# Two self-attentions rewritten as one pipeline over steps of four heads

**Profile.** The page is one execution under the profiler, slowest core; times in us unless marked ns, Lnnn a source line. Parts: engine busy times, 40 slices in busy tenths (PEclk is TensorE's granted clock), DMA queues, the critical chain, the costliest instruction groups (busy, mean ns, idle before and its releaser), DMA issues. The chain is left out here.

```text
span 6610.6 us, 118940 instructions
## 1 busy us (share of the span) xinstructions
PE 5132.5 (78%) x40849; PEld 3256.4 (49%) x40849; DVE 4050.2 (61%) x8634; ACT 2639.5 (40%) x3382; POOL 1841.4 (28%) x1602
## 2 busy tenths in 40 slices
PE   4777499999999976227677656999999999998541
PEld 3555355555555545125455434555655555655311
DVE  4555478778778753645444445666666666665448
ACT  1222145555555541212222222555555555554320
POOL 1000000000000012212222213666666666666100
PEclk9777689999999987557788676999999999999765
DMA  1111112212212200334444203443444334432000
GB/s 36 29 29 29 43 40 56 64 43 54 64 44 52 61 4 5 75 70 96 95 95 96 67 1 87 103 105 98 102 102 104 99 101 105 102 101 66 6 0 13
DMA packets 330669, 420.03 MB, mean 64 GB/s; under 512 B 95432, under 2 KB 213072, under 8 KB 328144
## 3 DMA queue, kind: packets, MB, share of 16 engines
q1 hardware_dynamic: 328912, 407.29, 25.7%
q10 hardware_dynamic: 1280, 6.56, 0.4%
HBM read 160.55 MB, written 95.70 MB: 39 GB/s over the span
## 5 line engine op out<-in xcount | busy, mean ns | idle before, releaser
L2682 DVE TENSOR_REDUCE c_maxima<-c_psA 128x1 f32<-128x512 f32 (+1 forms) x3328 | 2075.3, 664 | 724.1 <-PE c_psA L2456 675.6
L2321 ACT ACTIVATE YT<-c_psS 128x1024 f32<-128x1024 f32 (+1 forms) x1664 | 1633.5, 1021 | 1301.1 <-PE c_psS L2482 642.4
L2456 PE MATMUL c_psA<-c_KS,c_QS 96*128 96x512 f32 (+1 forms) x4096 | 1253.5, 394 | 118.4 <-DVE c_KP L2659 51.3
L2237 POOL TENSOR_TENSOR c_sums<-c_sums,YT 128x1024 f32<-128x1024 f32 x448 | 1063.0, 2373 | 93.4 <-POOL c_sums L2237 76.3
L2456 PEld LDWEIGHTS c_psA<-c_KS,c_QS 96*128 96x128 f32 x4096 | 663.2, 192 | 545.8 <-issue 263.4
L2499 PE MATMUL c_psO<-YT,XO 128*32 128x256 f32 (+1 forms) x9984 | 771.2, 389 | 2.2 <-ACT YT L2321 1.8
L2486 PE MATMUL c_psS<-c_QS,c_KS 98*128 98x256 f32 (+1 forms) x3328 | 505.9, 290 | 7.9 <-issue 7.1
L2482 PE MATMUL c_psS<-c_QS,c_KS 98*128 98x512 f32 (+1 forms) x1664 | 496.4, 411 | 6.8 <-issue 6.5
L2486 PEld LDWEIGHTS c_psS<-c_QS,c_KS 98*128 98x128 f32 (+1 forms) x3328 | 443.6, 186 | 85.6 <-issue 42.4
L2499 PEld LDWEIGHTS c_psO<-YT,XO 128*32 128x32 f32 (+1 forms) x9984 | 234.5, 108 | 352.1 <-issue 240.5
L518 POOL TENSOR_TENSOR a_EM<-a_E,later 128x128 f32<-128x128 f32 x512 | 215.0, 455 | 555.7 <-ACT a_E L612 555.7
(11 more groups left out here) (303 smaller groups left out, 7121.0 us busy)
## 6 DMA issues: line engine op xcount, KB each, us to landing
c_KS<-c_KP SPq DMA_DIRECT2D x1536, 64.0 KB, 2.0
c_KS<-c_KP SPq DMA_DIRECT2D x768, 72.1 KB, 2.1
c_KS<-c_k_parts SPq DMA_DIRECT2D x48, 800.5 KB, 10.8
c_k_parts<-c_KP SPq DMA_DIRECT2D x16, 1601.0 KB, 5.6
a_KS<-a_k_parts SPq DMA_DIRECT2D x48, 512.0 KB, 7.2
a_QS<-a_q_parts SPq DMA_DIRECT2D x48, 512.0 KB, 13.5
c_QS<-c_q_parts SPq DMA_DIRECT2D x192, 128.0 KB, 2.6
c_q_parts<-c_QP SPq DMA_DIRECT2D x80, 256.0 KB, 2.0
```

The source lines that it names most:

```text
L2237: nc.gpsimd.tensor_tensor(sums[:, :, :], before, E[:, (k * KT + q) % ER, :, :], ALU.add).then_inc(added, 1)
L2321: nc.scalar.activation(E[0:n, (k * KT + kt) % ER, :, :], psS[0:n, (k * KT + kt) % SR, :, :], ACT.Exp, scale=scale).then_inc(exped, 1)
L2456: ins = mm(psA[:, slot, j * n:j * n + n], QS[0:MAX_AT, slot_q, g if small else 0, hh, qt * P:qt * P + P], KS[0:MAX_AT, slot_k, g if small ...
L2682: nc.vector.tensor_reduce(maxima[:, qt, heads[0]:heads[0] + len(heads), c], src, AX.X, ALU.max).then_inc(free[job[0]], 1)
```

**Old kernel.**

- median of 3 runs: 6612.25 us (6598.54 to 6613.89)
- profiled execution: 6612.28 us, span 6610.6 us
- TensorE matmul busy: 5132.5 us (78%)
- VectorE busy: 4050.2 us (61%)
- ScalarE busy: 2639.5 us (40%)
- GpSimd busy: 1841.4 us (28%)
- granted TensorE clock, whole span: 0.864 of full speed

**Task.**

```python
# layer 0: H, D = 16, 8; masked before the softmax
q, k, v = _heads(x @ Wq + bq), _heads(x @ Wk + bk), _heads(x @ Wv + bv)
att = einsum('bhqd,bhkd->bhqk', q, k) * scale
att = where(tril(ones((T, T))), att, -inf)
y = einsum('bhqk,bhkd->bhqd', softmax(att), v)      # + cross-attention, then @ Wp + bp
...
# layer 1: H, D = 16, 32; masked after the softmax, which runs over all keys
xn, yn = _ln(x, lnx_g, lnx_b), _ln(y, lny_g, lny_b)
q, k, v = einsum('bsc,hcd->bhsd', xn, wq), einsum('btc,hcd->bhtd', yn, wk), einsum('btc,hcd->bhtd', yn, wv)
a = softmax(einsum('bhsd,bhtd->bhst', q, k) * D ** (-0.5))
a = a * mask                                         # mask is 1 where the key is later than the query
x_out = x + einsum('bhst,bhtd->bhsd', a, v) @ li1_w + li1_b
```

**Patch.** Both functions are replaced by one, `self_attention`, with `small` for layer 0. Both stages now use fp32r in two parts. The maxima are computed two steps ahead, and the scores of step s + 1 are issued at the end of step s. Of the two jobs that place the maxima, ScalarE takes one. The projections of queries, keys and values and the output matmul of a batch each stand in another step of the batch (`QUERIES_AT, KEYS_AT, VALUES_AT, OUT_AT = 0, 1, 2, 3`); queries and keys are projected two batches ahead and the output comes one batch behind. GpSimd sums the denominators and normalizes in two halves, and masks a whole tile by one instruction. Layer 0's biases go into the copies out of PSUM, and the output bias into the residual ahead of the loop. The loop turns once for four batches.

```diff
-def attention(nc, r, name, w, *, D, cross, mask, kv_src, resid, dest):
+def self_attention(nc, r, name, w, *, D, kv_src, resid, dest):
...
-    TB = 1 if stepwise else 2
+    TB = 4
...
+    max_jobs = [(0, (0, 1, 2, 3)), (1, (0, 1)), (1, (2, 3))] if small else [(qt, hh) for qt in range(QT) for hh in ((0, 1), (2, 3))]
...
+    QUERIES_AT, KEYS_AT, VALUES_AT, OUT_AT = 0, 1, 2, 3
...
+    SLOTS = 3
...
   GpSimd:
+                def mask(at, kt):
+                    wait_apart(pool, r, exped, SR + KT * at.s + kt + 1)
+                    if kt == 0:
+                        wait_apart(pool, r, pv, at.s + 2)
+                    nc.gpsimd.tensor_tensor(EM[:, kt, :, :], E[:, (at.k * KT + kt) % ER, :, kt * P:kt * P + P],
+                                            later[:, :, :], ALU.mult).then_inc(masked, 1)
...
   ScalarE:
+                def step(t, k, last):
+                    at = At(t, k, last)
+                    if at.next_step:
+                        ring.take()
+                        place_maxima(at.ahead(1), ring.take())
...
+                    act.wait_ge(pv, at.s + 3)
...
+                        nc.scalar.activation(Y[:, at.par, at.g, :], psO[:, 0, :], ACT.Copy).then_inc(y_out, 1)
...
+                    if at.next_step:
+                        exps(at.s + 1, k + 1)
...
   TensorE:
+                def step(t, k, last, value_jobs):
+                    at = At(t, k, last)
+                    if at.next_step:
+                        rows = maxima_rows(at.s + 1)
+                    if at.after_next:
+                        g, slot, fills = at.ahead(2)
+                        if g == 0:
+                            wait_apart(pe, r, stacked[slot], 16 * STACK_DMAS * (fills + 1))
+                    some = max_jobs if at.after_next else []
+                    if small:
+                        weigh_upto_own(at, 0)
+                        score_maxima(at.ahead(2), some)
+                        weigh_upto_own(at, 1)
+                    else:
+                        tile_sums(at, 0)
+                        score_maxima(at.ahead(2), some[0:2])
+                        tile_sums(at, 1)
+                        score_maxima(at.ahead(2), some[2:4])
+                    if at.queries:
+                        wait_apart(pe, r, copied, COPIES * (at.b + 3))
+                        project(wq, xq, at.par)
+                    if at.keys:
+                        project(wk, xk, at.par)
+                    if at.values:
+                        value_jobs = values(1 - at.par)
+                    if at.out:
+                        output(at.b - 1, 1 - at.par)
+                    if not small:
+                        weigh_later(at)
+                    if at.next_step:
+                        for job in rows:
+                            pe.wait_ge(free[job[0]], emptied(job))
+                        score(at.s + 1, at.ahead(1))
...
   VectorE:
+                def step(t, k, last):
+                    at = At(t, k, last)
+                    if at.next_step:
+                        place_maxima(at.ahead(1))
+                    if at.after_next:
+                        take_maxima()
+                    if at.queries:
+                        low(QP, 0, (at.b + 2) * 2 * UQ)
+                    if at.keys:
+                        low(KP, 1, (at.b + 2) * 2 * UQ + UQ)
+                    if at.values:
+                        ring.take(VJ)
+                    if at.after_batch and at.g == 0:
+                        invert(at.b - 1)
+                    if at.after_batch and at.g in (1, 2):
+                        spread_sums(at.b - 1, 2 * (at.g - 1))
+                    if at.out:
+                        output(at.b - 1)
...
-        attention_in_bf16_parts(nc, r, "a0", own, D=8, cross=False, mask="before", kv_src=r.QT, resid=r.X, dest=r.X)
+        self_attention(nc, r, "a0", own, D=8, kv_src=r.QT, resid=r.X, dest=r.X)
...
-                attention(nc, r, "a1", own, D=32, cross=False, mask="after", kv_src=r.YT, resid=r.A, dest=r.XO)
+                self_attention(nc, r, "a1", own, D=32, kv_src=r.YT, resid=r.A, dest=attended)
```

More of the change, by code:

```diff
@@ L246, in attention @@
+    SLOTS = 3
+    PAD = -jobs_of_turn % SLOTS
     ER = 4
     SR = 2
[L248 to L272, removed]
+    SUMS = NG - 1 if small else NG
+    class At:
+        def __init__(self, t, k, last):
+            self.t, self.k, self.last = t, k, last
+            self.s, self.b, self.g = t * LAST + k, t * TB + k // NG, k % NG
+            self.par = k // NG % 2
+            self.next_step = not (last and k >= LAST - 1)
+            self.after_next = not (last and k >= LAST - 2)
+            self.projects = not (last and k // NG + 2 >= TB)
+            self.values = self.g == VALUES_AT and not (last and k // NG + 1 >= TB)
+            self.queries = self.g == QUERIES_AT and self.projects
+            self.keys = self.g == KEYS_AT and self.projects
+            self.stacks = self.g == VALUES_AT and self.projects
+            self.source = self.g == OUT_AT and not (last and k // NG + 3 >= TB)
+            self.after_batch = k >= NG
+            self.out = self.g == OUT_AT and self.after_batch
+        def ahead(self, n):
+            k = self.k + n
+            return k % NG, k // NG % 2, self.t * (TB // 2) + k // NG // 2
@@ L295, in attention @@
[L295 to L302, removed]
+        KP = sb("KP", [P, GU, 2, T], F32R)
@@ L465, in turn, with body @@
+                def body(t, last):
                     ring.turn(t)
-                    for k in range(TB * NG):
+                    for k in range(NG, LAST + (0 if last else NG)):
                         step(t, k, last)
                     if not last:
+                        ring.take(PAD)
                         ring.done()
-                if cross:
-                    load_kv(0)
-                for ui in range(ahead):
-                    ring.take(UJ)
-                    stack(0, ui)
@@ L476, in _ @@
-                values()
-                if cross and not stepwise:
-                    load_kv(1)
-                ring.take(len(max_jobs) + ROW_JOBS)
+                sp.wait_ge(cleared, n_stacks)
+                for u in range(2):
+                    ring.take(UQ)
+                    write_parts(q_parts, QP, q_written, u)
+                    ring.take(UQ)
+                    write_parts(k_parts, KP, k_written, u)
+                    stack(u, u, None)
+                ring.take(VJ + NM + ROW_JOBS + NM + 1)
@@ L480, in _ @@
+                for k in range(NG):
+                    step(0, k, False)
                 with sp.Fori(0, TURNS - 1) as t:
[L481 to L482 removed]
+                    body(t, False)
+                body(TURNS - 1, True)
             @block.gpsimd
             def _(pool):
[L486 to L492 removed]
@@ L567, in _ @@
-                values()
-                if not stepwise:
-                    source(1)
-                ring.take(len(max_jobs) + ROW_JOBS)
+                pool.sem_inc(summed, 1)
+                source(0, 0)
+                source(1, 1)
+                pool.wait_ge(copied, 2 * COPIES)
+                if not small:
+                    for hh in range(HG):
+                        ins = nc.gpsimd.tensor_copy(later[:, hh, :], r.later[:, :])
+                    ins.then_inc(later_made, 1)
+                    pool.wait_ge(later_made, 1)
@@ L571, in _ @@
+                ring.take(4 * UQ)
+                for _ in range(VJ):
+                    job = ring.take()
+                    pool.wait_ge(full[job[0]], filled(job))
+                source(2, 0)
+                pool.wait_ge(copied, 3 * COPIES)
+                ring.take(NM + ROW_JOBS + NM + 1)
+                for k in range(NG):
+                    step(0, k, False)
                 with pool.Fori(0, TURNS - 1) as t:
-                    turn(t, False)
-                turn(TURNS - 1, True)
+                    body(t, False)
@@ new lines, in values_of @@
+                def values_of(slot):
+                    per = KT // VJ
+                    for kt in range(0, KT, per):
+                        job = ring.take()
+                        act.wait_ge(full[job[0]], filled(job))
+                        src = psA[:, job[0], 0:per * VW].rearrange("p (k h d) -> p k h d", k=per, d=D)
+                        out = V[slot][:, kt * H * VC:(kt + per) * H * VC].rearrange("p (k h c) -> p k h c", k=per, c=VC)
+                        nc.scalar.activation(out[:, :, :, 0:D], src, ACT.Copy).then_inc(free[job[0]], 1)
@@ L635, in turn, with body @@
+                def body(t, last):
                     ring.turn(t)
-                    out_before = ring.last()
-                    for k in range(TB * NG):
-                        out_before = step(t, k, last, out_before)
+                    for k in range(NG, LAST + (0 if last else NG)):
+                        step(t, k, last)
                     if not last:
+                        ring.take(PAD)
```

(173 more changed lines are left out.)

1507 lines of the change are left out of this document (319 added, 1188 removed).

**After the run.** Faster: a run takes 9.7% less time than it did.

The changed kernel takes 5968.28 us (median of 4 runs, 5962.49 to 5970.28), the kernel before 6613.07 us beside it (4 runs, 6598.54 to 6617.38): a ratio of 0.9027, with a 95% interval of 0.9011 to 0.9043, or 645 us less.

A forecast was written before the change was run, and what follows sets the result against it. Dependences, with a low clock in the gaps, were taken to bound both self-attentions. Stages of 390 and 495 us save 600 us, with some 10 us more of extras less the bias matmuls: 6010 us, range 5890 to 6140 us.

The forecast's parts named there:

- bound by dependences: Both self-attentions, 643 and 845 us: no engine is full, TensorE busy 479 and 603 us, so dependences bound them.
- the clock low in the gaps: Both self-attentions: idle gaps come with a granted clock of 0.74 and 0.77, against 1.00 in the cross-attention stretch.
- TensorE's work at full clock: Both self-attentions: busy time times granted clock, about 355 us for the first and 464 us for the second.
- the placing within a step: First self-attention, 5.6 us step: TensorE waits for VectorE to place the same step's maxima, two copies in 1.31 us.
- what was left over: First self-attention: beyond four steps of 22.5 us, almost 18 us of a batch go to projections, stacking, normalizing and output.
- 6.1 us a step: First self-attention after the change: the time taken for each step, 390 us in all.
- some 10 us more: Added to the forecast for memsets, bias adding and filling the pipeline, less the bias matmuls that go.
- The matmul work stays nearly the same: Both self-attentions: the change was expected to leave TensorE's matmul work almost as it was.
- VectorE's step: Self-attention loops: three or four reductions and a copy of 0.69 us each, plus batch work, some 4.5 to 5.5 us.
- 7.7 us a step: Second self-attention after the change: the time taken for each step, 495 us in all.
- The way to end slower: Both self-attentions: three-slot ring and in-order waits stall TensorE, clock near 0.75, longer prologues, 6640 us; slower given 0.04.
- The DMA share: Second self-attention: 0.41 over 845 us is 346 us of full engines, below the new time.

**Why the prediction was right, and where it was off.**

The forecast was 6010 us, with a range of 5890 to 6140; 5968 us were measured. It held that the two self-attentions were bound by dependences with the clock low in the gaps, and that a pipeline would bring both close to TensorE's work at full clock.

**Dependences bound both stages: shown.** With only the output and its normalization put back to the end of their own batch, the kernel took 6254.09 us, 286 us of the 645 back. With only the maxima put back to one step ahead, it took 6102.76 us, 134 us back; with both 6367.69 us, 399 back. With the projections lumped into two steps and VectorE placing all maxima on top of that, it took 6473.55 us, 505 back. Not all of that was lost in the kernel before: the batch end that was put back leaves its sum and multiplications to GpSimd, and TensorE waited there for 214.9 us with two things undone and 225.6 us with four, where it waited 146.4 us in the kernel before. Without this difference some 330 and 426 us are left, an estimate from the waits alone and more than half of the gain. The main cause of the 645 us is therefore the order of the work: TensorE no longer waits at the end of a batch for sum, reciprocal, shuffles and multiplications, up to 6.6 us at a time before and some 7.4 us where they are put back, nor in each step for the maxima to be placed. The 131 us that are left with four things undone stay open, and with the longer batch end some 210 us: layer 0's fewer matmuls and other parts, the whole-tile masks and the earlier projections are in them, and none was put back by itself.

**Which dependence: named, but not weighed.** The prediction told of the placing within a step first, and of the batch end as part of what was left over, 18 us of a batch of 40. In the runs the batch end put back costs more (286 us) than the maxima one step ahead (134 us). But by its own waits the kernel before lost 146.4 us at batch ends and 77 and 97 us on the maxima and their placing, so that which of the two weighed more there is not shown. A long wait does count for more than its length: with the batch end put back, sixteen waits of 118.2 us in all, TensorE's busy time in layer 0 also grew, from 342 to 377 us at a clock of 0.80, while the short waits for the placing, 78.9 us in all, left it at 347 us.

**The clock: right as a follower, not as the cause.** In the kernel before, matmuls that nothing reads, put into layer 0's waits, raised the granted clock from 0.75 to 0.93 and shortened that stage by 65.9 us. The change shortened it by 309.4 us. The 65.9 us are the least that the clock costs there, as it did not come to 1.00; layer 1 was not tried. Eight output matmuls took 2.08 us at a granted clock of 0.50 behind a wait of 6.58 us, and 1.16 us at 1.00 behind a filled one: the two levels of the clock, 1.2 and 2.4 GHz. The Trainium skill, in "TensorE: Matmul & The Clock Gate", Part 1, names these as the cold and the busy state of the array; the trace agrees, with the granted clock at 0.50 while little runs (from 450 to 500 us of the new trace) and at 1.00 over the 355 us of layer 0's loop.

**The step that missed: layer 0's time per step, the size of a term.** The forecast took 6.1 us a step, 253 us less for the stage; it became 309.4 us less. In the new trace a batch of layer 0 takes 21.5 us (one write of queries at 176.91, the others at 155.44 and 133.99), 5.4 us a step. TensorE's work at full clock had been put at 355 us, from 479 us at a mean clock of 0.74, and 35 us were allowed above it. The new loop, at a clock of 1.00, keeps TensorE busy for 330 us and takes 355 us with its gaps. So the work was put 25 us too high and the allowance 10 us; another 21 us lie outside these two stretches, at the stage's start and end (85.5 us before and 64.1 us now), where the forecast allowed some 10 us more. "The matmul work stays nearly the same" is where the first of these failed. Two heads now share a matmul of the scores and masks, which changes the count (3218 records instead of 4160) and hardly the columns; but of the 192 bias matmuls of the kernel before, which took 80 us by their own durations, overlapping with their neighbours', 18 are left. How much of the 25 us is theirs was not isolated. VectorE's step, put at 4.5 to 5.5 us, came to some 4.1 us (259.42 us over 64 steps).

**Layer 1 was nearly right.** 7.7 us a step was forecast, 495 us for the loop; a batch takes 29.7 us, 7.4 a step, but the two that cross a turn of the loop take 41.4 and 41.0 us, which makes some 498 us. The stage fell by 336.9 us against 350. Layer 0's miss of 56 us and layer 1's of 13 the other way nearly make up the 42 us by which the result lies under the forecast.

**The way to end slower** was a ring of three slots and in-order waits that keep TensorE stalling. It did not come: TensorE's largest wait in layer 0's loop comes to 7.1 us in all. The DMA share was rightly called no bound, but it came to 0.69 of layer 1's stage, and showed at the loop's turn.

**What to carry to other kernels.**

Look in the list of waits not only for the frequent ones but for the few long ones: in layer 0, 15 waits of up to 5.6 us at batch ends made 83.5 us, more than the 89 waits of up to 1.3 us in the steps (76.6 us), and eight matmuls behind such a wait took 2.08 us instead of 1.16. A chain over three engines that closes a batch belongs into the next batch's steps, with a second buffer for its result. To price the clock apart from the waits, fill the waits with idle matmuls: what the stage gains is the least that the clock costs; here it came to 0.93 and not to 1.00.

**What the runs showed of the hardware.**

A loop's turn can be dear. In layer 1 TensorE stands still twice for over 9 us, and no engine's work ends the wait (GpSimd and TensorE on the timeline of the changed kernel):

```profile
2776.62 2.48 POOL L431 TENSOR_TENSOR a_EM<-XO,a_later_heads 128x512 f32<-128x512 f32 x2 [0.86 <-ACT XO L556]
2784.52 0.51 PEld L660 LDWEIGHTS a_psA<-identb,a_max_parts 128*2 128x2 bf16 x6 [9.47 <-issue]
2784.53 0.69 PE L660 MATMUL a_psA<-identb,a_max_parts 128*2 128x128 bf16 x5 [9.27 <-issue]
```

The matmul is the first of the loop's body, and what it needs from VectorE was made at 2772.4. The DMA queues from 2773 to 2786 us (packets, MB, share of 16 engines):

```profile
q1 hardware_dynamic: 2182, 2.15, 98.6%
q8 instruction: 3, 0.05, 2.0%
```

The stacks of the batch after next, 3 MB, were just being loaded, and TensorE goes on when they are through. In layer 0, where the DMA share of the stage is 0.16, the same wait is at most 1.7 us long. The Trainium skill, "Runtime: NRT & Kernel Launch", Instruction fetch mechanics, says that a taken branch out of the instructions held makes the engine wait until DMA has fetched its target. The traces fit that, with the fetch queueing behind the stacks. With the output put back to the end of its own batch, TensorE came to the same turn when the loads were through (DMA share 0.00 from 2977 to 2979 us), and the wait was 1.1 us, both times:

```profile
2979.12 0.69 PE L659 MATMUL a_psA<-identb,a_max_parts 128*2 128x128 bf16 x5 [1.14 <-issue]
```

No run moved the loads alone away from the turn, so it is well supported, and not isolated, that they hold the turn up.
